# The feed-forward weight product moved one chunk earlier, its tiles and gates spread over chunks 2 and 3

**Profile.** One profiled execution on the slowest core, in us unless ns is written; L12 is line 12 of the kernel. 1 busy time (PEld: TensorE's weight loads), 2 busy tenths in 40 slices (PEclk: granted clock), 3 DMA queues, 4 the chain that ended last, 5 costly groups with the idle time before them and its releaser, 6 DMA issues.

```text
span 2972.1 us, 37589 instructions; the slowest of 8 cores (2949.0 to 2972.1 us)
## 1 busy us (share of the span) xinstructions
PE 2317.1 (78%) x10048; PEld 956.1 (32%) x10048; DVE 2635.6 (89%) x1584; ACT 2067.5 (70%) x2690; POOL 2455.3 (83%) x844
## 2 busy tenths in 40 slices
PE   4976877878876777777778877877868778778789
PEld 3432333333332222223223333333323333333334
DVE  5855999999979999999989999999899999999961
ACT  5756777777767777777777777777766666667641
POOL 5856988899869988988878888888788988888842
PEclk9988999999998998898989999999979999999999
DMA  8885222232233222222242222222252232232233
GB/s 220 226 219 167 61 71 71 71 85 65 54 89 117 72 71 64 68 64 61 71 135 72 71 71 91 66 64 71 70 200 75 93 103 75 93 103 83 80 106 133
DMA packets 158371, 285.55 MB, mean 96 GB/s; under 512 B 76559, under 2 KB 78991, under 8 KB 156824
## 3 DMA queue, kind: packets, MB, share of 16 engines
q1 hardware_dynamic: 154712, 260.08, 27.8%
q0 software_dynamic: 3456, 23.07, 5.3%
HBM read 235.00 MB, written 92.15 MB: 110 GB/s over the span
## 4 chain that ended last, share of the span: by engine, by line
DVE 32%; PE 27%; issue 19%; ACT 14%; POOL 4%; DMA 3%; DVEq 1%; SPq 1%; ACTq 0%; POOLq 0%
DVE hb L851 26%; PE psf L1192 7%; ACT psf L1070 7%; PE psf L1261 6%; PE psf L1306 5%; PE psf L1247 3%; POOL pbf L1500 3%; PE psf L1294 3%; DVE dl L816 2%; ACT uc L977 1%; DVE yb L829 1%; ACT L1070 1%; DMA lnx<-x_tm 1%; PE psf L1211 1%; ACT sp L1021 1%
## 5 line engine op out<-in xcount | busy, mean ns | idle before, releaser
L1500 POOL TENSOR_TENSOR pbf<-wu,brep 128x2048 bf16<-128x2048 bf16 x512 | 2076.6, 4065 | 284.1 <-DVE hb L851 261.7
L851 DVE TENSOR_TENSOR_SCAN hb<-psf,hst,pbf 128x1024 bf16<-128x1024 f32 x768 | 1746.3, 2330 | 83.2 <-ACT psf L1070 80.9
L1070 ACT ACTIVATE psf<-dl,aneg 128x1024 f32<-128x1024 f32 x1024 | 1135.8, 1115 | 484.5 <-DVE hb L851 468.3
L1261 PE MATMUL psf<-hb,idb 128*128 128x512 bf16 x2048 | 585.2, 417 | 402.4 <-DVE hb L851 401.1
L851 DVE TENSOR_TENSOR_SCAN hb<-psf,pbf 128x1024 bf16<-128x1024 f32 x256 | 566.8, 2269 | 56.4 <-ACT psf L1070 35.7
L1247 PE MATMUL psf<-uc,wdt 128*128 128x512 bf16 x2032 | 510.5, 415 | 130.8 <-ACT uc L977 122.2
L1261 PEld LDWEIGHTS psf<-hb,idb 128*128 128x128 bf16 x2048 | 186.6, 104 | 764.0 <-issue 653.5
L1192 PE MATMUL psf<-xh,win 128*128 128x512 bf16 x1536 | 381.0, 397 | 11.7 <-ACT uc L977 9.4
L1247 PEld LDWEIGHTS psf<-uc,wdt 128*128 128x128 bf16 x2032 | 210.1, 105 | 426.0 <-issue 234.6
L1211 PE MATMUL psf<-upre,cdg 128*128 128x512 bf16 x1024 | 237.6, 386 | 0.1
L1306 PE MATMUL psf<-uc,win 128*128 128x512 bf16 x1008 | 228.1, 379 | 0.0
(11 more groups left out here) (100 smaller groups left out, 1719.2 us busy)
## 6 DMA issues: line engine op xcount, KB each, us to landing
wdt<-wdt_sp SPq DMA_DIRECT2D x64, 512.0 KB, 3.9
win<-win_sp SPq DMA_DIRECT2D x48, 512.0 KB, 3.4
lnx<-x_tm SPq DMA_DIRECT2D x44, 512.0 KB, 4.2
brep<-b_sp SPq DMA_DIRECT2D x32, 512.0 KB, 6.6
out_tm<-lnx SPq DMA_DIRECT2D x32, 512.0 KB, 2.7
yb_sp<-yb SPq DMA_DIRECT2D x63, 256.0 KB, 3.5
cdg<-cd_sp SPq DMA_DIRECT2D x48, 256.0 KB, 3.0
sz_sp<-zr SPq DMA_DIRECT2D x48, 256.0 KB, 2.8
```

Source lines behind the costliest of these rows:

```text
L851: h.tensor_tensor_scan(hb[:, m % 8, :], decays(m), pbf[:, m // 2 % 3, s % 2, :], 0.0 if c == 0 else hst[:, j, s:s + 1], ALU.mult, ALU.add) ...
L1070: h.activation(decays(m), dl[:, q % 2, :], AF.Exp, scale=aneg[:, q % NJ, s:s + 1]).then_inc(a_da, 1)
L1261: x = h.matmul(yps[:, p * HT:(p + 1) * HT], idb[:], hb[:, m % 8, p * HT:(p + 1) * HT], start=(s == 0), stop=False)
L1500: h.tensor_tensor(pbf[:, m // 2 % 3], wu[:, q % 2, None, :].broadcast_to([128, 2, TS]), brep[:, 2 * k:2 * k + 2, :], ALU.mult).then_inc(g_ ...
```

**Starting point.**

| what | value |
|---|---|
| median of the runs | 2971.6 us |
| the profiled execution's own time | 2973.89 us |
| its span (slowest of 8 cores) | 2972.1 us |
| busy: TensorE (PE), VectorE (DVE), ScalarE (ACT), GpSimd (POOL) | 78%, 89%, 70%, 83% |
| VectorE busy in 100 us of chunk 1 (1100 to 1200 us) | 98.16 us |
| VectorE busy in 100 us of chunk 3 (2400 to 2500 us) | 93.18 us |
| last 100 us (from 2872): TensorE and VectorE in 2900 to 2972.1 us | 65.67 us, 8.30 us |

**Computes.**

```python
xn = _layernorm(x)                      # (8, 4096, 1024)
# recurrent branch
u, z = jnp.split((_layernorm(xn) * ln_gamma + ln_beta) @ in_proj_w, 2, axis=-1)   # 2 x 2048
u = silu(depthwise_conv4(u) + conv_b)
Bm = (u @ x_proj_w)[..., 16:]           # 16 states
delta = softplus(u @ dt_proj_w + dt_proj_b)
h = h * exp(delta * A) + (u * delta) * Bm    # scan over the tokens, for each state
y = (h.sum(states) + u * D_param) * silu(z)
s = y @ out_proj_w + xn
# feed-forward branch
g = silu(tanh(xn @ weight @ aux_weight1 @ aux_weight2 + bias))
return x + s * g
```

**Patch.** M is made in the slots of chunk 1. It is kept from there on, so first products of 12 tiles are made in chunk 2; ScalarE copies them to SBUF and they are stored to DRAM and loaded again in chunk 3. The first products of the other 20 tiles are made in chunk 3 and copied from PSUM by ScalarE. Each slot of chunk 3 after the first has one stretch that takes tanh and silu of two tiles, straight in SBUF. The gates of six of the last eight tiles are stored to DRAM and loaded back after the last GpSimd product; the last two are made after the last decay. After the last slot only the second products of 8 tiles, their products with the gates and the sums with x are left, in the order of TAIL, the first tile's second products being issued ahead of the last sum over states. GpSimd's casts of the 20 weight blocks that M and out_proj need are done in slots 1 to 20 and not 9 to 28. The step tables change with it. OUT has four variants of a slot of chunk 3, of which one is shown.

```diff
+EARLY = (1, 2, 3, 4, 6, 7, 8, 9, 11, 12, 13, 14)
...
+    {"g": (16,), "d": (6, 6), "rl": (8, 9), "ex": (8, 10), "ln": (9, 10),
+     "dd": (10, 12), "f0": (12,), "c0": (15, 15), "t": (4,), "s0": (4,),
+     "a0": (3, 4), "x0": (7,)},
...
     if key in ("m", "mo"):
-        return q // NJ == 2
+        return q // NJ == 1
+    if key in ("n", "no"):
+        return 2 * NJ < q <= 2 * NJ + len(EARLY)
...
+def gate_tiles():
+
+    out, late = [], NIN
+    for j in range(NJ):
+        pair = [out_tile(NQ - NJ + j + 1, k) for k in range(OJ.get(j + 1, 0))]
+        while len(pair) < 2:
+            pair.append(late)
+            late += 1
+        out += pair
+    return out
+
+
+GT = gate_tiles()
+PRE = [GT[2 * j + 1] for j in EARLY]
+FS = PRE + [o for o in GT if o not in PRE]
+TAIL = GT[-2:] + [o for o in range(NIN, NT) if o not in GT[-2:]]
+
+
+def f_tile(q, k):
+
+    c, j = divmod(q, NJ)
+    return GT[2 * j + k] if q >= 0 and c == NCH - 1 else None
+
+
+def tail_tile(o):
+
+    return o >= NIN and GT.index(o) < 2 * NJ - 2
...
             def load_wt(q, p):
-                if q > 2 * NJ:
+                if q > NJ:
                     filled(h, p, "m", q - 1)
+                else:
+                    h.wait_ge(a_ze, NJ)
                 h.dma_start(out=ze[:, p, :], in_=wz_sp[
...
+            def store_f(n):
+                for p in range(2):
+                    read_out(h, p, "f", PRE[n])
+                h.dma_start(out=f_sp[:, n, :],
+                            in_=fst[:, n % 2, :]).then_inc(d_fs, 16)
+
+            def load_f(j):
+                n = EARLY.index(j)
+                f_stored(h, len(EARLY))
+                if tail_tile(GT[2 * j - 1]):
+                    h.wait_ge(d_gs, 16 * gates_kept(2 * j))
+                else:
+                    h.wait_ge(g_x, GT[2 * j - 1] + 1)
+                h.dma_start(out=gt[1], in_=f_sp[:, n, :]).then_inc(d_fl, 16)
+
+            def store_g(i):
+                h.wait_ge(a_si, i + 1)
+                h.dma_start(out=g_sp[:, GT[i] - NIN, :],
+                            in_=gt[i % 2]).then_inc(d_gs, 16)
...
+            def load_g():
+                h.wait_ge(d_gs, 16 * (NT - NIN - 2))
+                h.wait_ge(g_b, 8 * NQ)
+                for o in range(NIN, NT):
+                    if tail_tile(o):
+                        h.dma_start(out=gl[:, o - NIN, :],
+                                    in_=g_sp[:, o - NIN, :]).then_inc(
+                                        d_gl, 16)
...
+                if q == 2 * NJ:
+                    store_mm(1)
+                    h.wait_ge(d_mms, 32)
+                    h.dma_start(out=lnx[:], in_=mm_sp.rearrange(
+                        "p h n -> p (h n)")).then_inc(d_mm, 16)
+                    h.wait_ge(d_bst, 32)
+                    h.wait_ge(d_fbs, 16)
+                    h.dma_start(out=fb3, in_=fb_sp).then_inc(d_fb, 16)
+                    for n in range(NT - 3, NT):
+                        xn_kept(h, n)
+                    load_xf(0)
+                    load_xf(1)
+                if c == 2:
+                    if 1 < j < len(EARLY):
+                        load_xf(j)
...
-            def apply(o, p, src):
-                g = gt[o % 2][:, p * HT:(p + 1) * HT]
-                h.wait_ge(a_si, o + 1)
+            def apply(n, p, src):
+                g = gate_of(n)[:, p * HT:(p + 1) * HT]
+                gate_made(h, n)
                 return h.tensor_tensor(g, src, g, ALU.mult)
...
-            for k in range(2):
+            for n in range(NIN, NT):
                 for p in range(2):
-                    o = out_tile(NQ - 1, k)
-                    if o is not None and OV[k][p] >= S:
-                        filled(h, p, "s", o)
-                        apply(o, p, main[p]).then_inc(e_b[p], 1)
-            for o in range(NIN, NT):
-                for p in range(2):
-                    b = 6 - 2 * (o % 2) + p
-                    h.wait_ge(p_s, 2 * (o - NIN) + p + 1)
-                    apply(o, p, bank[b]).then_inc(v_t, 1)
+                    h.wait_ge(p_s, 2 * (n - NIN) + p + 1)
+                    apply(n, p, tail_bank(n - NIN, p)).then_inc(v_t, 1)
...
-            def tanh(o, p, src):
-                if o >= 2:
-                    h.wait_ge(g_x, o - 1)
-                return h.activation(gt[o % 2][:, p * HT:(p + 1) * HT], src,
-                                    AF.Tanh)
-
-            def silu_g(o):
-                h.activation(gt[o % 2], gt[o % 2], AF.Silu).then_inc(a_si, 1)
+            def f_copy(i, p):
+                filled(h, p, "f", GT[i])
+                if i >= 2 and p == 0:
+                    if tail_tile(GT[i - 2]):
+                        h.wait_ge(d_gs, 16 * gates_kept(i - 1))
+                    else:
+                        h.wait_ge(g_x, GT[i - 2] + 1)
+                h.activation(gt[i % 2][:, p * HT:(p + 1) * HT], main[p],
+                             AF.Copy).then_inc(e_b[p], 1)
+
+            def f_keep(n, p):
+                filled(h, p, "f", PRE[n])
+                if n == 0:
+                    h.wait_ge(p_ud, 2 * NJ)
+                    h.wait_ge(g_w, 2 * NJ)
+                elif n > 1:
+                    f_stored(h, n - 1)
+                h.activation(fst[:, n % 2, p * HT:(p + 1) * HT], main[p],
+                             AF.Copy).then_inc(e_b[p], 1)
+
+            def make_gate(i):
+                if GT[i] in PRE:
+                    h.wait_ge(d_fl, 16 * (NJ // 4 + PRE.index(GT[i]) + 1))
+                else:
+                    for p in range(2):
+                        read_out(h, p, "f", GT[i])
+                h.activation(gt[i % 2], gt[i % 2], AF.Tanh).then_inc(a_th, 1)
+                h.wait_ge(a_th, i + 1)
+                h.activation(gt[i % 2], gt[i % 2], AF.Silu).then_inc(a_si, 1)
...
+                    for r in due(q, s, "t"):
+                        for k in range(2):
+                            make_gate(2 * (r - 1 - (NQ - NJ)) + k)
                     for k in range(2):
-                        o = out_tile(slot_of(q, s, OT[k]), k)
-                        if o is not None:
-                            for p in range(2):
-                                filled(h, p, "f", o)
-                                tanh(o, p, main[p]).then_inc(e_b[p], 1)
-                            for p in range(2):
-                                read_out(h, p, "f", o)
-                            silu_g(o)
-
-            for o in range(NIN, NT):
-                for p in range(2):
-                    b = 2 * (o % 2) + p
-                    h.wait_ge(p_f, 2 * (o - NIN) + p + 1)
-                    tanh(o, p, bank[b]).then_inc(a_th, 1)
-                h.wait_ge(a_th, 2 * (o - NIN + 1))
-                silu_g(o)
+                        for p in range(2):
+                            for r in due(q, s, f"c{k}", p):
+                                f_copy(2 * (r - (NQ - NJ)) + k, p)
+            for s in range(S):
+                for k in range(2):
+                    for p in range(2):
+                        for r in due(NQ, s, f"c{k}", p):
+                            f_copy(2 * (r - (NQ - NJ)) + k, p)
+            for i in range(2 * NJ - 2, 2 * NJ):
+                make_gate(i)
...
+            def tail_s(t, p):
+                dst = tail_bank(t, p)
+                h.wait_ge(d_tl[t], 16 * NCH + 32)
+                for k in range(NJ - 1):
+                    h.matmul(dst, ybl[t % 7][:, k],
+                             wout[:, k, p * HT:(p + 1) * HT],
+                             start=(k == 0), stop=False)
+                for k in range(4):
+                    h.matmul(dst[:, k * 128:(k + 1) * 128],
+                             xnl[t][:, 4 * p + k], idb[:],
+                             start=False, stop=False)
+
+            def last_s(t, p):
+                dst = tail_bank(t, p)
+                h.wait_ge(v_yb, NQ)
+                t = TAIL[t] - NIN
+                return h.matmul(dst, yb[:, t * 128:(t + 1) * 128],
+                                wout[:, NJ - 1, p * HT:(p + 1) * HT],
+                                start=False, stop=True)
...
+            for p in range(2):
+                read_out(h, p, "f", GT[-1])
+                tail_s(0, p)
             for m in range(NQ * S - LAG, NQ * S):
                 y_sum(m)
-
-            for o in range(NIN, NT):
-                if o < NIN + 2:
-                    h.wait_ge(a_da, NQ * S)
-                    h.wait_ge(v_h, NQ * S)
-                else:
-                    h.wait_ge(a_th, 2 * (o - NIN - 1))
+            h.wait_ge(v_h, NQ * S)
+            for p in range(2):
+                tail_s(1, p)
+            for t in range(2):
                 for p in range(2):
-                    tile_f(o, p, bank[2 * (o % 2) + p]).then_inc(p_f, 1)
-                if o == NIN:
-                    for p in range(2):
-                        read_out(h, p, "s", NIN - 1)
-                elif o == NIN + 1:
-                    h.wait_ge(v_yb, NQ)
-                else:
```

(231 more changed lines are left out.)

161 lines of the change are left out of this document (57 added, 104 removed), and 50 rows, old and new, of tables (MLAST, MNEXT, MORE, OUT).

**Effect.** Faster: a run takes 1.3% less time than it did.

The kernel takes 2932.18 us (median of four runs, three of which lie between 2929.07 and 2933.1 us), against 2971.64 us before. The ratio of the two is 0.9868, with a 95% interval of 0.9849 to 0.9888: faster, by some 39 us.

The account below looks back on a forecast made before the run. VectorE was taken to bound the kernel while the slots run, TensorE alone the tail. Sum: 2971.6 - 40 (tail) - 8 (chunk 3) + 6 (chunks 0 and 1) - 2 (chunk 2) = about 2928 us; 2908 to 2950 us at 8 in 10.

Parts of the forecast that it names:

- Tail: 40 us forecast: Behind the last scan: TensorE's stretch falls from 102.5 to about 62 us, by about 33 us and about 7 us.
- all first products of the last eight tiles leave the path: Behind the last scan: 8 x 2 x 2.08, about 33 us, moved out of TensorE's path to the end.
- filling one tile's second products ahead of the last sums: Behind the last scan: one tile of second products is done ahead of the last sums, about 7 us less.
- Chunk 3: 8 us forecast: VectorE's waits before scans in chunk 3: 30 us over 15 slots in place of 37.5 us, so 8 us less.
- 2 us of wait a slot: Chunk 3: wait left by one 6.8 us ScalarE stretch a slot, placed where a third decay buffer covers more.
- Chunks 0 and 1: 6 us lost forecast: Chunks 0 and 1: 6 us added for M's copies and products in chunk 1 and GpSimd's earlier casts.
- The earlier casts on GpSimd: Chunks 0 and 1: they load GpSimd; counted within the 6 us added, without a size of their own.
- M's cost: Chunk 1: 64 more copies on ScalarE, some 38 us, and products on TensorE; counted within the 6 us added.
- Chunk 2: 2 us won forecast: Chunk 2: trading 64 copies for 24 gives perhaps 2 us back.

**Why the total was right and four of its terms were not.**

**Main cause.** The kernel is faster because the first products of the last eight tiles no longer stand behind the last scan. That stretch fell from 102.5 to 66.2 us. With the 16 halves of first products put back there, and nothing else changed, it took 100.6 us and the kernel 2970.88 us, against 2972.7 us for the kernel before the change on the same chip. The second part of the gain, 20.6 us in chunk 3, is nearly used up by 16.6 us lost in chunks 1 and 2.

**Tail: 40 us forecast, 36.3 us measured.** The step that all first products of the last eight tiles leave the path was right: 33 us forecast, 34.4 us by the run that put them back. The step that filling one tile's second products ahead of the last sums would take them off the path, 7 us, failed. They are issued there, but TensorE comes from the first products of the last two tiles, without a pause, and reaches them only as the last scan ends: 1.5 us after it on the slowest core (2861.50 against 2860.0 us), 0.1 to 0.3 us before it on the other seven. Beyond the first products the tail gained only 36.3 - 34.4 = 1.9 us. An earlier place for those last first products was not tried.

**Chunk 3: 8 us forecast, 20.6 us measured.** The prediction allowed 2 us of wait a slot for the new stretch of two tanh and two silu, and so 30 us in place of 37.5 us. Its idea that the place of the stretch matters was right; it put the stretch behind a decay that uses the third buffer (two places in PSUM take the decays in turn, and those of steps 3 and 6 have a third). The mis-sized term is the wait: before scans in 2230 to 2860 us it fell from 37.5 to 23.6 us, about 1.6 us a slot, and over the whole chunk and all of VectorE's work from 49.8 to 28.7 us (core 5). What it did not separate is how little the number of table loads matters. Cut in two, with two more loads a slot, the chunk took 663.4 us if the second part stood at step 7, just behind the other decay in the third buffer, and 719.7 us if it stood at step 9; with one stretch it took 673.1 us. With the second part at step 7 scans waited only 2.0 us for decays in 620 us of the chunk, and the same part two steps later costs 3.7 us a slot more (56 us over 15 slots). That the third buffer makes this difference fits the trace, in which three decays are made just ahead of the part at step 7 and one at step 9, but two pieces of softplus stand beside the part at step 9, and their share was not separated. How the 20.6 us divide between the place of the stretch and the four tiles fewer whose first products are made in this chunk was not run by itself.

The Trainium skill, ScalarE: Activation LUTs, section Rules for kernel authors, says to group functions by table set and to finish one set before the next. Here the run with two stretches a slot, the second at step 7, was the faster one by 9.7 us in chunk 3 with 30 more loads, so the measurement decides against that rule for this place; with the second at step 9 the chunk was 46.6 us slower than with one stretch. The same page of the Trainium skill, section What ACT_TABLE_LOAD costs, gives about 1283 ns for a load, which the rows of this case show as well, and a drain of about 1380 ns beside it, which they do not show: in slot 45 a load starts at 2065.51 us, 0.01 us after the end of the activation before it, and the next decay starts at 2066.81 us, 0.02 us after the end of the load.

**Chunks 0 and 1: 6 us lost forecast, 10.7 us measured.** The earlier casts on GpSimd cost nothing that shows in chunk 0 (+0.2 us). The forecast set M's cost from the number of copies and from the little that the chunk waited before; most of the loss, 7.1 us, sits in one slot and is a wait. There a product of M waited 5.75 us for a bank that VectorE's delta held, and ScalarE's queue held the decays behind the copy of that product. With delta two steps earlier for its second half and one for its first, the slot took 47.4 us and not 51.4 us. VectorE then stood 3.52 us ahead of the earlier delta, waiting for ScalarE's softplus. Before the change the slot had taken 44.3 us, and why the last 3 us stayed is open.

**Chunk 2: 2 us won forecast, 6.1 us lost measured.** The step failed because it counted copies, 64 against 24, and not the new wait. ScalarE stood 5.84 us in one slot until a store to DRAM had landed, whose place in SBUF the next output needs. With the store issued first in its slot, the wait was gone and the chunk took 641.0 us, as before the change (640.7 us), so that the 2 us did not show even then.

**The total** came to 2932 us against a forecast of 2928 us because the errors cancel: 12.6 us more gain in chunk 3, against 3.7 us less in the tail, 4.7 us more loss in chunks 0 and 1, and 8.1 us in chunk 2 that went the other way. The balance of these, 3.9 us, is close to the 4 us by which the forecast missed, so the agreement says little for the single terms.

**What to carry to other kernels.**

Where one engine alone runs behind the last step of the pipeline, work of its own that is done earlier comes off the end in full (34.4 us here), to be set against what it costs where it goes (16.6 us here); check that its queue has caught up by then, or work issued ahead of the last step slips behind it. Where one engine feeds another through a few buffers, the price of a block of other work depends on the step at which it stands (56 us for two steps here), so look at how many results are ready there; two short blocks in good places can beat one long block with half the table loads. Sum the waits by stage: the page's total of the wait before scans moved by 1 us while 14 us left one stretch of 630 us and 11 us came up in another of 550 us.

**What the runs showed that was not expected.**

Moving one tile's tanh and silu by two of the 16 steps of a slot, with the same instructions, was worth 56 us of 2920 us. A store of 512 KB that nobody reads for hundreds of microseconds held up the kernel by 5.84 us, since the place it is read from was needed at once: from its issue at 2057.63 us to ScalarE's next instruction took 4.36 us, and 1.5 us of the wait passed before it was issued. And a table load is followed by the next instruction almost without a gap: in slot 45 the load starts at 2061.99 us, takes 1.28 us, and the next activation starts at 2063.29 us.
